# Value matmuls one step later, bias additions tile by tile, sixteen tiles without queries first

## The edit

Three edits. Value matmuls of a slot go into the step two after the slot's own (three for the first slot of a unit) instead of one (two); the places that depended on the old step are recomputed (`ROWEND`). The bias additions of parts 0 to 2 move from ahead of the output projection to behind the third weight piece of the first column block, one tile at a time, the bias loads go ahead of the x loads, and each x tile has a semaphore of its own. The first block does sixteen tiles without queries first instead of twelve, and GpSimd issues one piece of the query weights in each of the first sixteen tiles instead of two in each of the first eight.

```diff
--- before.py
+++ after.py
@@ -84,11 +84,12 @@
     for k in range(4):
         for h in range(2):
             o += [("P", "ytr", pt, k, h), ("E", "ytr", pt, k, h)]
-    o += [("E", "bias", pt, k, 0) for k in range(4)]
     for cb in range(4):
         for s in range(4):
             for k in range(4):
                 o.append(("P", "o", pt, (cb, s), k))
+                if cb == 0 and s == 2:
+                    o.append(("E", "bias", pt, k, 0))
                 if s == 3:
                     o.append(("E", "o", pt, cb, k))
     o += [("W", 6), ("E", "sq", pt, 0, 0), ("E", "ln", pt, 0, 0), ("W", 3)]
@@ -282,7 +283,7 @@
                 uss = sb(sA, "uss", [128, 16], F32)
                 usr = sb(sA, "usr", [128, 4], F32)
 
-                LEAD = 12
+                LEAD = 16
                 ORD = [2 * k + 1 for k in range(LEAD)]
                 for j in range(NJ):
                     ORD.append(2 * j)
@@ -359,9 +360,8 @@
                                         xb[i % 2][:, C + x * 64:C + (x + 1) * 64].unsqueeze(1)
                                         .broadcast_to([128, 2, 64]), op=ALU.mult)
                             y.then_inc(tbk, 1)
-                            if i < 8:
-                                for k in (2 * i, 2 * i + 1):
-                                    piece(wqb[k // 4], wq[k // 4], k % 4, lwq[k // 4])
+                            if i < 16:
+                                piece(wqb[i // 4], wq[i // 4], i % 4, lwq[i // 4])
 
                     @blk.scalar
                     def _(a):
@@ -561,7 +561,7 @@
             ss = sem("s_mm"); tnh = sem("s_tanh"); msk = sem("s_mask"); ex = sem("s_exp")
             pv = sem("pv_mm"); yev = sem("pv_evac"); yst = [sem("y_store0"), sem("y_store1")]
             vsm = sem("vs_mm"); vsc = sem("vs_copy")
-            ldy = [sem(f"f_y{i}") for i in range(4)]; ldx1 = sem("f_x"); ldbo = sem("f_bias"); bia = sem("f_biasadd")
+            ldy = [sem(f"f_y{i}") for i in range(4)]; ldx1 = [sem(f"f_x{i}") for i in range(4)]; ldbo = sem("f_bias"); bia = sem("f_biasadd")
             ytr = sem("f_ytr"); ytc = sem("f_ytc")
             wus = sem("w_used"); omm = sem("o_mm"); oev = sem("o_ev"); xst = [sem(f"x1_store{i}") for i in range(4)]
             fvar = sem("f_var"); fsd = sem("f_sd"); fap = sem("f_apply"); fnb = sem("f_nbias"); ftr = sem("f_tr"); ftc = sem("f_trc")
@@ -580,9 +580,9 @@
             NS = slot_base(G * NJ)
             SLOT = [(u, kc) for u in range(G * NJ) for kc in range(2 * (u // G) + 2)]
 
-            PVAT = [[] for _ in range(NS + 4)]
+            PVAT = [[] for _ in range(NS + 5)]
             for n, (u, kc) in enumerate(SLOT):
-                PVAT[n + 2 if kc == 0 else n + 1].append(n)
+                PVAT[n + 3 if kc == 0 else n + 2].append(n)
             NA = max(i for i, x in enumerate(PVAT) if x) + 1
 
             def last_units(n):
@@ -655,15 +655,15 @@
                             s.wait_ge(dmm, q0)
                     else:
                         s.wait_ge(vsm, 2)
-                    for k in range(4):
-                        s.dma_start(p.x1(k), xp[2 * (r0 + k) * 128:(2 * (r0 + k) + 1) * 128, 0:C]) \
-                            .then_inc(ldx1, 16)
                     if p.n < 3:
                         for i in range(4):
                             if r0:
                                 s.wait_ge(ost[i], 4 * q0)
                             s.dma_start(B.xr[i][:], bo[None, i * 512:(i + 1) * 512].broadcast_to([128, 512])) \
                                 .then_inc(ldbo, 16)
+                    for k in range(4):
+                        s.dma_start(p.x1(k), xp[2 * (r0 + k) * 128:(2 * (r0 + k) + 1) * 128, 0:C]) \
+                            .then_inc(ldx1[k], 16)
                 elif kind == "loady":
                     r = r0 + a
                     s.wait_ge(yst[0], 16 * (2 * r + 2))
@@ -754,7 +754,7 @@
                 elif kind == "bias":
                     if a == 0:
                         v.wait_ge(ldbo, 64 * min(p.n + 1, 3))
-                        v.wait_ge(ldx1, 16 * (p.r0 + 4))
+                    v.wait_ge(ldx1[a], 16 * (p.n + 1))
                     for i in range(4):
                         x = p.x1(a)[:, i * 512:(i + 1) * 512]
                         y = v.tensor_tensor(x, x, B.xr[i][:], op=ALU.add)
@@ -1110,7 +1110,9 @@
                 free = slot_free(ringo)
                 for w, (kind, p, a, b) in enumerate(ringo):
                     B.at[(kind, p, a, b)] = w
-                A0 = slot_base(4 * G) + 1
+
+                ROWEND = [next(n for n in range(NA) if G * r + G - 1 in last_units(n)) for r in range(NJ)]
+                A0 = ROWEND[3] + 1
                 order = part_order(parts[0]) + pass_order(passes[0], NF, parts[1]) + part_order(parts[1]) \
                     + pass_order(passes[1], NF, parts[2]) + part_order(parts[2])
                 order.insert(order.index(("P", "rt", parts[2], 0, 0)), ("E", "loadx", parts[3], 0, 0))
@@ -1130,7 +1132,7 @@
                     if x[0] == "A":
                         done = x[1]
                     elif x[1] == "loady":
-                        assert done >= slot_base(G * (x[2].r0 + x[3] + 1))
+                        assert done >= ROWEND[x[2].r0 + x[3]]
 
                 with nc.Block() as blk:
                     @blk.sync
```

## The program it belongs to

```python
q = rope(rmsnorm(ln(x) @ Wq.T))            # 16 heads of 128
k = rope(rmsnorm(ln(x) @ Wk.T))            # 4 groups of 128
v = ln(x) @ Wv.T                           # 4 groups of 128
att = softmax(50 * tanh(mask(q @ k.T / sqrt(128)) / 50))
x = x + (att @ v) @ Wo.T + bo
z = ln(x)
gate = z @ W_gate + lora(z) + expert_lora(z)      # 2048 -> 5504, 8 experts, top 2, rank 8
up   = z @ W_up   + lora(z) + expert_lora(z)
h = silu(gate) * up
out = x + h @ W_down + lora(h) + expert_lora(h)   # 5504 -> 2048
```

## The kernel as it stood

| what | value |
|---|---|
| median of 3 runs | 3636.29 us |
| profiled execution, its own time | 3628.57 us |
| its span (slowest core; all cores 3614.5 to 3627.0) | 3627.0 us |
| TensorE matmuls busy | 3379.6 us (93%) |
| ScalarE busy | 1613.1 us (44%) |
| VectorE busy | 1039.8 us (29%) |
| GpSimd busy | 302.2 us (8%) |
| share of the chain that ended last: PE / DMA / DVE / issue / ACT | 73% / 3% / 3% / 3% / 2% |
| granted TensorE clock, mean of the cores | 0.962 to 0.970 |

### Profiler output for the unedited kernel

How to read it: one execution, slowest core, us unless ns; L and a number is a source line. 1 busy time by engine, 2 the same in 40 slices (tenths; PEclk the granted TensorE clock), 3 DMA queues, 4 the chain that set the end, 5 groups by cost and what they waited for, 6 DMA issues and landing times.

```text
span 3627.0 us, 59262 instructions; the slowest of 8 cores (3614.5 to 3627.0 us)
## 1 busy us (share of the span) xinstructions
PE 3379.6 (93%) x19348; PEld 1637.1 (45%) x19348; DVE 1039.8 (29%) x2161; ACT 1613.1 (44%) x3401; POOL 302.2 (8%) x596
## 2 busy tenths in 40 slices
PE   5999996888999999977999999988889999999999
PEld 2444443444444444434444444444444444444444
DVE  4778874243222111123111110123331111110001
ACT  4655544766666666646666666656220000000000
POOL 2100000000010011100101001100000000000000
PEclk9999996599999999989999999999899999999999
DMA  9422113374666768764777777875554444445664
GB/s 211 132 89 80 69 42 90 107 135 86 122 116 110 120 125 162 142 143 103 111 112 117 111 126 136 147 165 130 127 126 74 75 77 79 80 75 114 122 122 93
DMA packets 117858, 408.06 MB, mean 113 GB/s; under 512 B 13504, under 2 KB 22208, under 8 KB 109376
## 3 DMA queue, kind: packets, MB, share of 16 engines
q0 software_dynamic: 70848, 264.02, 45.3%
q1 hardware_dynamic: 46720, 140.24, 11.7%
HBM read 617.86 MB, written 50.33 MB: 184 GB/s over the span
## 4 chain that ended last, share of the span: by engine, by line
PE 73%; DMA 3%; DVE 3%; issue 3%; ACT 2%; SPq 0%; ACTq 0%; DVEq 0%; POOLq 0%
PE pb L966 33%; PE pb L999 16%; PE pb L1278 8%; PE pb L1262 5%; PE pb L900 5%; PE pb L971 2%; DMA xr<-bo 2%; ACT qe L1190 2%; DVE fst L772 1%; PE pb L981 1%; PE pb L936 1%; DVE hm L760 1%; PE pb L1272 1%; DMA out<-xr 1%; DMA idf<-idf_in 0%
## 5 line engine op out<-in xcount | busy, mean ns | idle before, releaser
L966 PE MATMUL pb<-ln2f,ring 128*128 128x512 bf16 x4128 | 992.8, 379 | 3.3 <-DVE wT L829 3.3
L1180 ACT ACTIVATE qe<-pb 128x512 f32<-128x512 f32 x1088 | 650.7, 598 | 715.2 <-PE pb L1262 696.7
L1190 ACT ACTIVATE qe<-qe 128x512 bf16<-128x512 f32 x1088 | 677.8, 623 | 20.1 <-DVE qe L1211 20.1
L966 PEld LDWEIGHTS pb<-ln2f,ring 128*128 128x128 bf16 x4128 | 383.2, 98 | 385.5 <-issue 5.2
L1278 PE MATMUL pb<-vt,qe 128*128 128x129 bf16 x4352 | 440.3, 229 | 118.2 <-ACT qe L1190 86.8
L1278 PEld LDWEIGHTS pb<-vt,qe 128*128 128x128 bf16 x4352 | 306.5, 101 | 468.1 <-issue 375.1
L1262 PE MATMUL pb<-qe,kf 128*128 128x512 bf16 x1088 | 439.9, 408 | 16.8 <-DVE vsb L1241 7.8
L842 DVE SCALAR_TENSOR_TENSOR sg<-tg,pb 128x512 f32<-128x512 f32 x172 | 118.4, 688 | 859.6 <-ACT tg L734 859.6
L734 ACT ACTIVATE tg<-pb 128x512 f32<-128x512 f32 x172 | 102.2, 594 | 581.3 <-PE pb L971 581.3
L999 PE MATMUL pb<-ring,hm 128*128 128x512 bf16 x1376 | 338.4, 379 | 0.0
L966 PE MATMUL pb<-hm,ring 128*128 128x512 bf16 x1376 | 311.0, 379 | 0.9 <-DVE wT L829 0.9
(11 more groups left out here) (127 smaller groups left out, 2607.5 us busy)
## 6 DMA issues: line engine op xcount, KB each, us to landing
ring<-wgu POOLq DMA_DIRECT2D x258, 544.0 KB, 5.7
ring<-wd POOLq DMA_DIRECT2D x132, 512.0 KB, 6.5
xb<-xp SPq DMA_DIRECT2D x32, 1088.0 KB, 5.7
ring<-wo POOLq DMA_DIRECT2D x64, 512.0 KB, 6.6
hm<-xp SPq DMA_DIRECT2D x16, 1024.0 KB, 15.1
x1d<-hm SPq DMA_DIRECT2D x16, 1024.0 KB, 9.9
wqb<-wq POOLq DMA_DIRECT2D x16, 512.0 KB, 18.7
qT<-qout SPq DMA_DIRECT2D x16, 512.0 KB, 2.6
```

The lines of the kernel that those rows point to most:

```text
L966: t.matmul(wide(pb[bank][:, 0:512]), w[:, c * 128:(c + 1) * 128], pt.rhs(c), start=(c == 0), stop=False)
L1180: a.activation(tsb[n % 3], pb[SBK[n % 2]][:, 0:512], ACT.Tanh, scale=SCALE_IN).then_inc(tnh, 1)
L1190: a.activation(esb[n % 6], tsb[n % 3], ACT.Exp, scale=50.0).then_inc(ex, 1)
```

## Forecast, written ahead of the run

TensorE, busy 93% of the span, was taken as the bound. Terms 35 + 22 + 8 + 2 = 67 us off 3636 gave about 3569, set at 3575 us for returning waits, range 3548 to 3612.

## Timing with the edit

Change in run time: -3.8%.

The changed kernel takes 3499.91 us (median of 4 runs; before 3637.8 us in the same comparison). The ratio of the times is 0.9619, 95% interval 0.9596 to 0.9643: 3.8% faster, about 138 us. One of the four (3920.74 us; the others took 3492.84 to 3500.81), like some executions of most kernels here, the one before among them, ran with the clock of one die reduced; the ratios, and the times given for the experiments, leave such executions out.

The account below looks back on a forecast made before the run.

Parts of the forecast that it names:

- Value matmuls: Value matmuls one step later: exceeds the usual wait for an exp; 35 us counted of the 71 without the bias wait.
- Attention alone stays near its ScalarE time, at a low clock: Attention alone: stays near its ScalarE time, 95.24 of 114 us busy, at a low clock of 0.53.
- Bias: Bias additions behind weight pieces, loads ahead of x tiles: data there in time; 22 us of idle and 8 us of clock.
- The mechanism of the 22 us: Three stretches with bias loads on the chain: additions should find their data; 22 of TensorE's 29.5 us idle won.
- The 8 us of clock: Same three stretches, where TensorE runs at 0.72, 0.83 and 0.85 of its clock: 8 us counted for clock.
- the prediction's remark on y loads: Some of the 67 us returns as waits on y loads and evacuations, so 3575 us instead of about 3569.
- Tile order and lighter early loads: Early tiles and query-weight loads: order leaves the matmuls as they are; lighter early loads may give 2 us.
- The rival, stalls of the second column block by late x tiles: Bias additions still wait for x tiles, later value matmuls delay evacuations: about 3665 us; slower by over 1%, chance 0.04.

## Review

### Why the prediction was right in direction and too small

The prediction was 3575 us with a range of 3548 to 3612; the kernel took 3499.91 us, ratio 0.9619 (0.9596 to 0.9643).

The main cause of the gain is that TensorE no longer waits for the exp ahead of each slot's value matmuls. With the values one step later and nothing else, the kernel took 0.9748 of the time before (0.9718 to 0.9777), some 92 of the 138 us. That it is the wait, and not the new order, is shown by the kernel before with its exps cut to a quarter of their columns (0.30 instead of 0.62 us): no matmul moved, and the gate stages of the first two passes fell from 448 to 427.6 and 426.4 us, where the change has 427.5 and 426.3.

**Value matmuls: 35 us predicted, some 92 measured.** This step failed. The prediction took the 86.8 us that the matmul rows stand idle before value matmuls as all that they wait, and counted half of what was left without the bias. Of the 86.8 us, 63 stand in the three projection stages, the stalls by the bias among them, and 12.7 in attention alone; with only the values moved, these stages came out 10.4 and 4.9 us shorter. In the gate and down stages the list has nearly nothing, 0.7 us and 2.1 us in the two passes' stretches, so the prediction put them at nothing, and there the change won 70.6 us. A matmul's record is longer than the step to the next one: 0.38 us for the scores, while the values can follow after 0.21 us. So in a slot where the values began after 0.48 us, a stall of 0.27 us (0.48 - 0.21) left only 0.10 us open on the matmul row, and the prediction had priced only what stands open there. The page of before did show it, one row further down in its costliest groups, on the weight loader (idle us behind the mean, and what ended most of it):

```profile
L1278 PEld LDWEIGHTS pb<-vt,qe 128*128 128x128 bf16 x4352 | 306.5, 101 | 468.1 <-issue 375.1
```

The weight loader's waits before, whole span, give the count:

```profile
PEld pb L1278 <- issue: 375.1, 642, 16.0
```

In the two passes' gate and down stretches there were 379 of these waits (189 + 190), 182.9 us in all; the change won 70.6 us there, 0.19 us for each. The label "issue" hides the cause; the timeline tells it: in 900 to 1250 us, 88 of the 93 such loads start 0.06 to 0.12 us after an exp's end. The Trainium skill, "Perfetto Trace Analysis", section "Identifying the Most-Contended Engine", warns that matmul busy time is no good measure of how near a kernel is to its limit, and asks for the share of the peak arithmetic and the busy share of the weight loads instead. The trace agrees: matmuls were busy 93% of the span before and 94% after, while the kernel became 3.8% faster; weight loads were busy 45% and 47%. The same page, section "Tensor Engine Instruction (MATMUL, LD_WEIGHTS)", says that the end of a TensorE record is estimated; the 0.38 us in both kernels, with the next start at 0.48 or 0.21 us, fits it.

**Attention alone stays near its ScalarE time, at a low clock: right but for the clock.** It fell from 133.4 to 128.9 us only, although the granted clock rose from 0.53 to 0.72 there; ScalarE is busy 91.35 of 103 us. With the values where they were and the exps cut to a quarter, the stage took 114.2 us.

**Bias: 30 us predicted, 22 of idle time and 8 of clock; 17 to 32 measured** with the bias additions alone moved (0.9932, 0.9913 to 0.9952). The mechanism of the 22 us was right: the waits for bias loads left the chain, and TensorE's idle time in the three projection stages fell by 17.5 us (90.4 to 72.9, sums of the cores' medians). The 8 us of clock did not come: the granted clock of these stages was 0.92, 0.90 and 0.91 with and without. With the whole change loads of y are waited for longer, as the prediction's remark on y loads allowed: 20.5 us in all, 12.7 before. Whether bias and values help each other is open: in the three projection stages the profiles show 40.7 us off with the whole change and 10.4 + 14.9 with one of the two alone, but the whole times of the three parts (92 + 25 + 21) add up to the 138.

**Tile order and lighter early loads: 2 us predicted, 15 to 28 measured** with these alone changed (0.9942, 0.9924 to 0.9960). The mechanism, lighter early loads, was right in part, and its size was not. The thirteenth tile, with the same twelve before it, begins 7.7 us earlier when one piece of the query weights is loaded a tile instead of two. The order, which the prediction put at nothing, gave some 5 us: where tiles with and without queries took turns, TensorE stood idle 5% (8 us of 160). Together the first block lost 12.8 us.

**The rival, stalls of the second column block by late x tiles: it did not come about.** With the bias additions alone moved they wait 5.1 us for x tiles in all, and with the whole change the three projection stages are 40.7 us shorter.

### What to carry to other kernels

A stream of matmuls that shows 98% busy and no waits can still stall before every group whose weights another engine has just made: read the weight loader's idle time and the step from one matmul's start to the next, in the timeline, before pricing a change of distance. If TensorE consumes an operand made one step earlier, try one step more of distance; here, once the loader's waits were down to 0.2 us, a further step bought nothing. A part of a change that looks neutral (the order of tiles, the spread of loads) is priced by the idle share of the stretches that it touches, and compared on all cores: on core 1 alone the lighter loads gained only 1.7 us by the thirteenth tile, on the median of the eight cores 7.7.

### What the runs showed of the hardware

A pause of some 0.25 us in the weight loader behind a score matmul of 512 columns cost nothing (81 such waits in 350 us, with the stream as fast as without them), while pauses of 0.47 us on average cost 5%. A matmul record of 0.38 us stood over steps of 0.21 us to the next matmul, so that a stall of 0.27 us left only 0.10 us open on the matmul row.

Loads of x landed later with more weight pieces loaded beside them: 11.5 to 12 us after their issue with two pieces of 512 KB a tile, 8 to 9 us with one.

The granted clock in attention alone rose from 0.53, nearly all of it at the lower level of 1.2 GHz, to 0.72, nearly half of it at the upper one of 2.4 GHz, though TensorE's busy share there was no higher (89.10 of 114 us before, 75.90 of 103 after, with 460 and 450 weight loads).
